# Moving element-wise sums and output scaling between the vector, scalar and GpSimd engines in a two-block MetaFormer kernel

**Profile.** How to read it: one execution, slowest core, us unless ns; L and a number is a source line. 1 busy time by engine, 2 the same in 40 slices (tenths; PEclk the granted TensorE clock), 3 DMA queues, 4 the chain that set the end, 5 groups by cost and what they waited for, 6 DMA issues and landing times.

```text
span 775.9 us, 16916 instructions
## 1 busy us (share of the span) xinstructions
PE 756.9 (98%) x6351; PEld 720.7 (93%) x6351; DVE 682.4 (88%) x1797; ACT 523.3 (67%) x1393; POOL 187.7 (24%) x175
## 2 busy tenths in 40 slices
PE   9999999999999999999999999999999999999984
PEld 4899999999999999999999999999999999999984
DVE  7878889999999899898989989899998989974887
ACT  2667585867759495684948668495775948668571
POOL 4221221412131221312123121321413123121125
PEclk9999999999999999999999999999999999999997
DMA  6000000000000000000001000000100000000004
GB/s 155 1 2 1 3 15 2 16 2 18 1 17 2 17 1 2 16 1 18 16 2 32 1 17 17 18 16 3 32 1 18 16 17 18 1 9 9 5 13 110
DMA packets 29583, 12.82 MB, mean 17 GB/s; under 512 B 28892, under 2 KB 29373, under 8 KB 29502
## 3 DMA queue, kind: packets, MB, share of 16 engines
q1 hardware_dynamic: 29502, 11.74, 6.3%
HBM read 6.92 MB, written 4.82 MB: 15 GB/s over the span
## 4 chain that ended last, share of the span: by engine, by line
PE 86%; DVE 9%; issue 2%; POOL 1%; ACT 1%; DMA 0%; DVEq 0%; POOLq 0%
PE yp L615 30%; PE hp L519 9%; PE hp L520 8%; PE hp L521 8%; PE aux L581 6%; PE aux L536 5%; PE aux L542 4%; PE aux L510 4%; DVE den L1329 2%; PE aux L575 2%; PE aux L576 2%; PE yp L473 2%; PE aux L530 1%; PE aux L562 1%; DVE ln_st L1148 1%
## 5 line engine op out<-in xcount | busy, mean ns | idle before, releaser
L615 PE MATMUL yp<-w2s,h 128*112 128x96 f32 x2688 | 323.2, 260 | 1.6 <-DVE ratio L1332 1.6
L903 ACT ACTIVATE h<-hp 128x448 f32<-128x448 f32 (+1 forms) x384 | 193.6, 504 | 187.9 <-PE hp L521 184.1
L615 PEld LDWEIGHTS yp<-w2s,h 128*112 128x112 f32 x2688 | 304.1, 178 | 6.5 <-DVE ratio L1332 2.7
L1638 POOL TENSOR_TENSOR ln_rstd<-ln_var,minus_half 112x7 f32<-112x7 f32 x63 | 112.0, 1777 | 404.8 <-DVE ln_var L1167 404.8
L519 PE MATMUL hp<-uh,w1h 97*128 97x448 f32 (+1 forms) x384 | 163.2, 425 | 0.0
L1197 DVE SCALAR_TENSOR_TENSOR conv<-xpad,taps,conv 96x784 f32<-96x784 f32 x124 | 127.7, 1030 | 3.9
L520 PE MATMUL hp<-ul,w1h 97*128 97x448 f32 (+1 forms) x384 | 130.9, 341 | 0.0
L521 PE MATMUL hp<-uh,w1l 97*128 97x448 f32 (+1 forms) x384 | 130.5, 340 | 0.0
L914 ACT ACTIVATE part<-yp,gates 112x96 f32<-112x96 f32 x448 | 117.3, 350 | 0.4 <-PE yp L615 0.4
L1278 DVE TENSOR_TENSOR tok<-tok,part 112x384 f32<-112x384 f32 (+1 forms) x128 | 68.6, 536 | 29.9 <-ACT part L914 29.0
L521 PEld LDWEIGHTS hp<-uh,w1l 97*128 97x128 f32 x384 | 72.1, 188 | 3.2
(11 more groups left out here) (196 smaller groups left out, 1182.8 us busy)
## 6 DMA issues: line engine op xcount, KB each, us to landing
tok<-in_x_dram SPq DMA_DIRECT2D x16, 294.0 KB, 3.0
out_dram<-y SPq DMA_DIRECT2D x12, 294.0 KB, 2.9
out_dram<-u SPq DMA_DIRECT2D x2, 294.0 KB, 3.2
w_raw<-in_L_ffn_w_dram SPq DMA_DIRECT2D x1, 576.0 KB
w2s<-in_L_ffn_w_dram SPq DMA_DIRECT2D x1, 576.0 KB, 5.2
kst<-in_const_dram SPq DMA_DIRECT2D x1, 531.0 KB, 4.2
b_raw<-in_L_ffn_b_dram SPq DMA_DIRECT2D x21, 1.5 KB
out_dram<-x SPq DMA_DIRECT2D x1, 294.0 KB, 2.9
```

What stands on the lines that cost most here:

```text
L615: last = mm(yp[seg % 2][0:TP, i * CH:(i + 1) * CH], hbuf[k % 4][:, i * TP:(i + 1) * TP], w2s[:, e, c, :], start=(c == 0 and i == 0), stop= ...
L903: nc.scalar.activation(hbuf[k % 4][:, 0:wd], hp[k % 3][:, 0:wd], ACT.Gelu).then_inc(gelu_done, 1)
L1638: gp.tensor_tensor(rstd[k][:, :], var[k][:, :], minus_half[:, :], ALU.pow).then_inc(rstd_ready[k], once)
```

**Timings so far.**

| | before |
|---|---|
| time, median of 3 runs (lowest to highest) | 778.91 us (777.21 to 779.56) |
| profiled execution: its time, its span | 777.91 us, 775.9 us |
| TensorE (PE) busy | 756.9 us, 98% |
| VectorE (DVE) busy | 682.4 us, 88% |
| ScalarE (ACT) busy | 523.3 us, 67% |
| GpSimd (POOL) busy | 187.7 us, 24% |
| chain that ended last | PE 86%, DVE 9%, issue 2%, POOL 1%, ACT 1% |
| x3's sum on GpSimd (L1670), 15 times | 24.2 us, 1616 ns each |
| output scale on ScalarE (L969), 6 times | 5.2 us, 867 ns each |
| granted TensorE clock | 0.995 of full speed |

**Task.**

```python
x = x + _L0_conv_ref(_ln_c(x), L0_conv_w)
t = _to_tokens(x)
t = t + _L0_ffn_ref(_ln_t(t), L0_ffn_gate_w, ...)
x = _from_tokens(t, x)
x = x + _L1_conv_ref(_ln_c(x))          # "x3" in the kernel: tok + ratio
t = _to_tokens(x)
t = t + _L1_ffn_ref(_ln_t(t), L1_ffn_W1, ...)   # out = x3 + clip(scale * y2)
x = _from_tokens(t, x)
...
# _L1_ffn_ref, for each group of images, after both matrix products:
gamma = jnp.max(jnp.abs(ag))
xq = xq.at[g * gs:(g + 1) * gs].set(jnp.clip(ag * QB / (gamma + EPS), -QB + EPS, QB - EPS))
```

**Change tried.** In the steps, ScalarE no longer scales any output, and VectorE makes outputs i = 0 and 1 as it made i = 2: scale and upper clip in one instruction, lower clip and the sum with x3 in another. The x3 sum of each step moves from GpSimd to VectorE, directly behind the second half of the ratio. GpSimd keeps the reciprocal square roots (`pow`), the gates' stack and its share of the tail, the last x3 sum and three outputs among it. The semaphore counts of `y2_scaled` follow.

```diff
@@ ScalarE, step
-                if doing_m:
-                    for group, i in out_images(n, j, g, steady):
-                        if i < GROUP - 1:
-                            y2_scale(group, i)
@@ VectorE
             def out_shared(group, i):
 
-                if i < GROUP - 1:
-                    dve.wait_ge(y2_scaled, (GROUP - 1) * group + i + 1)
-                    v.tensor_scalar(y2[i][:, :, :], y2[i][:, :, :], CLIP, -CLIP, ALU.min, ALU.max).then_inc(out_steps, 1)
-                else:
-                    image_out(group, i, y2[i], x3[(GROUP * group + i) % X3_SLOTS], out_done[i])
+                image_out(group, i, y2[i], x3[(GROUP * group + i) % X3_SLOTS], out_done[i])
@@ VectorE, step
                 if doing_b:
                     window_ratio(b, (1,))
+                    if b >= X3_SLOTS:
+                        dve.wait_ge(out_done[(b - X3_SLOTS) % GROUP], (b - X3_SLOTS) // GROUP + 1)
+                    dve.wait_ge(x3_steps, X3_DONE * b + X3_DONE)
+                    v.tensor_tensor(x3[b % X3_SLOTS][:, :, :], tok[sb_][:, :, :], ratio[:, :, :], ALU.add).then_inc(x3_ready, 1)
                 if doing_a:
                     low(ul[sa], uh[sa], 0, aux[0], uh_ready, a, ul_ready)
@@ VectorE, tail
-                dve.wait_ge(y2_scaled, (GROUP - 1) * (GROUPS - 2) + GROUP)
+                dve.wait_ge(y2_scaled, GROUP)
@@ GpSimd, step
-                if doing_b:
-                    if b >= X3_SLOTS:
-                        pool.wait_ge(out_done[(b - X3_SLOTS) % GROUP], (b - X3_SLOTS) // GROUP + 1)
-                    pool.wait_ge(x3_steps, X3_DONE * b + X3_DONE)
-                    gp.tensor_tensor(x3[b % X3_SLOTS][:, :, :], tok[sb_][:, :, :], ratio[:, :, :], ALU.add).then_inc(x3_ready, 1)
...
-                if doing_m:
-                    for group, i in out_images(n, j, g, steady):
-                        if i < GROUP - 1:
-                            pool.wait_ge(out_steps, GROUP * group + i + 1)
-                            gp.tensor_tensor(y2[i][:, :, :], y2[i][:, :, :], x3[(GROUP * group + i) % X3_SLOTS][:, :, :], ALU.add).then_inc(out_done[i], 1)
@@ GpSimd, tail
-                    hold(y2_scaled, (GROUP - 1) * (GROUPS - 2) + i + 1)
+                    hold(y2_scaled, i + 1)
```

**Forecast.** The prediction took TensorE, busy 98% of the span, to bound the kernel. Its terms, 1.3 + 1.0 - 0.5 = +1.8 us, gave 780.7 us, range 777.8 to 784.0.

**Effect.** New time over old: 1.0039, so close to no change.

The kernel takes 782.0 us (780.59 to 782.82, 6 runs) against 778.76 us before (777.21 to 779.56, 6 runs): a ratio of 1.0039, 95% interval 1.0029 to 1.0049, so 3.2 us slower. The profiled execution took 782.13 us, with a span of 780.0 us.

A forecast was written before the change was run, and what follows sets the result against it.

The forecast's parts named there:

- its first term: Step 14's first product: xn comes 1.3 us later and already held TensorE for 1.1 us, so 1.3 us lost.
- its second: Five other steps behind a moved output: 0.2 us of loss each, as short idle times and slack take the rest, 1.0 us.
- Its own way to a slower kernel: Each step from the seventh on loses the whole carried delay, six times about 0.9 us, for 784 us.
- TensorE bounds, relief of ScalarE and GpSimd buys almost nothing by itself: Whole kernel: TensorE is busy 98%; ScalarE (67%) and GpSimd (24%) do not hold it, so relieving them buys almost nothing.
- VectorE gains 18 us: VectorE: fifteen x3 sums at 0.86 us, 12.9 us, plus six outputs at 0.86 us each, 5.2 us; together 18 us.
- the x3 sum carries 0.5 us on to xn: VectorE behind the ratio: 0.36 us idle absorbs part of the 0.86 us sum; some 0.5 us is carried to xn.
- step 14 loses 1.3 us, as xn already held TensorE for 1.1 us in it: At xn: carried x3 delay and an output's 0.86 us make xn 1.3 us later, all lost on TensorE.
- the five other steps behind a moved output lose 0.2 us each, 1.0 us: TensorE does not wait for xn there; short idle times and slack take the rest of the delay: 1.0 us lost.
- 0.5 us comes back, as x3 is ready sooner and VectorE waits less for the load and for GpSimd's powers: x3 is ready 0.75 us sooner, the load starts sooner, and VectorE waits less: 0.5 us taken off.
- the tail keeps its split: Tail: its division of work stays as before; no gain or loss entered in the sum.

The follow-up runs named there:

- a swap within the stretch: The changed kernel with one VectorE convolution tap (1.03 us) moved from just ahead of xn to behind it in steps 5, 8, 11, 14: 783.0 us, ratio 1.0059.

**Why the prediction was right, and where its sum was wrong.**

Forecast were 780.7 us, +1.8 us, a range of 777.8 to 784.0, and chances of 0.50 for the same time and 0.40 for slower. Measured were 782.0 us, +3.2 us or 0.39% (0.29 to 0.49%). The direction held, and so did the mechanism, that added work on VectorE makes the normalised xn late and TensorE waits for it. The sum was short by 1.4 us, and that it came as near as this is in part luck: its first term, 1.3 us for one step, rested on a misread row and was 0.6 us too large, its second, 1.0 us for five steps, was 1.8 us too small. Its own way to a slower kernel, each of the six steps losing its whole delay, describes three of the six.

**The main cause.** The six outputs that VectorE now makes by itself stand in a stretch in which VectorE has no gap, and this stretch ends in two operands that TensorE needs at once: the normalised xn of the window ratio and the last convolution tap. Before, xn ended 0.14 us ahead of its matmul in steps 8, 11 and 14, no more than where TensorE does wait for it. After, TensorE waits 1.0 us for it in each of these and 0.3 us in step 15. With the outputs moved alone, the kernel took 781.85 us against 778.4 (+3.5 us); with the x3 sums moved alone, 777.84 us (no loss, interval -0.19% to +0.01%). A scratch sum of 0.86 us put six times on VectorE in the old kernel costs 2.1 us where the outputs stand, and nothing in the middle of the following steps, where VectorE's idle times follow (0.42 and 0.50 us in step 8). What counts is the place on VectorE, not its total and not the relief of the other engines. Of the 1.4 us by which the outputs cost more than the scratch sums, part is that an output takes longer (0.95 against 0.77 us), and the rest is not shown.

**Step "TensorE bounds, relief of ScalarE and GpSimd buys almost nothing by itself": held as to ScalarE, half right as to GpSimd.** Moving the outputs alone relieved both, and the kernel lost in full. But GpSimd's x3 sum had a cost on VectorE that the forecast did not see, told below.

**Step "VectorE gains 18 us": missed by a third.** It gained 12.6 us (682.4 to 695.0). The moved sums cost what the shape's rows said (858 and 859 ns) and the scale with clip 0.56 us, not 0.50, which makes 18.4 us. But the expert sums of 112x288 next to the old x3 sum became shorter, 33.2 us to 28.9 us for the 64 of them. That leaves 14.1 us, and added up instruction by instruction VectorE's time rose by 14.0 us; the busy time rose less, as neighbouring records overlap by up to 0.1 us and busy time counts that once.

**Step "the x3 sum carries 0.5 us on to xn": missed, it carries next to none.** The forecast took the idle 0.36 us as the only cushion and subtracted it from 0.86. In the step that it looked at (635 to 658 us, the one ahead of step 14's first product), VectorE's way from the ratio to xn grew by 1.03 us, 0.95 of it the output's, so 0.08 us is the sum's; with the x3 sums moved alone TensorE waited for xn 0.17 us in one step. In the kernel before, the expert sum behind that idle time took 0.77 us instead of 0.45, since GpSimd was adding x3. That came back, and so did some waits of VectorE for the load into `tok`: 3.9 us before, 1.6 us after, as x3 is ready sooner.

**Step "step 14 loses 1.3 us, as xn already held TensorE for 1.1 us in it": misread.** The row was the total over the span, one wait of 1.1 us, and it lies in the tail, at 745 us. In step 14 no wait was listed; xn ended 0.14 us before the matmul started. The conclusion that all delay is paid there still held, by luck, because there was no slack. But the way to step 14 grew by 0.68 us, not 1.3: 0.94 us was lost at xn and 0.28 us came back at a matmul of the second product.

**Step "the five other steps behind a moved output lose 0.2 us each, 1.0 us": the term that was too small.** They lost 0.92 us (to step 8), 1.35 us (to 11, with 0.40 us at the matmul that reads the maxima of y1), 0.51 us (to 15) and nothing (to 9 and 12): 2.8 us. "TensorE does not wait for xn there" had been taken for slack. A wait of zero says nothing of how much delay may be added: in steps 8 and 11 xn ended 0.14 us ahead of its matmul, in step 15 0.48 us, in steps 9 and 12 1.07 us, and only the last two took the delay for free (0.18 us is left of it). These numbers were in the trace before the change.

**Step "0.5 us comes back, as x3 is ready sooner and VectorE waits less for the load and for GpSimd's powers": the size held, the source did not.** The steps other than 8, 11, 14 and 15 gave 0.4 us back. In the trace that is 0.6 us on the way to step 2, where TensorE waits less at the matmuls of the gates' stack and of the experts' bias, and 0.3 and 0.2 us on the ways to 7 and 10, less 0.4 us each on the ways to 3 and 4, where TensorE now waits for `ul` behind the x3 sum. So the early steps, put at nothing, lost and gained too.

**Step "the tail keeps its split" (counted as nothing): held.** From step 15 to the tail both kernels take 41.9 us.

**What to carry to other kernels.**

Before work is put on an engine that feeds the bottleneck, read for each repetition of the loop how long ahead of its reader each operand is ready, up to the next idle time of the feeding engine, and compare it with the same distance where the reader does wait. Here 0.14 us was no slack and the added time was paid, at 1.07 us a delay of 0.9 us was free, and a list of waits shows zero in both. The same added sum cost 2.1 us ahead of such a deadline and nothing ahead of idle times of the feeding engine, while a swap within the stretch only handed the wait to the next operand in line. When a sum is taken off GpSimd, count also what VectorE's instructions beside it get back.

**What the runs showed of the hardware.**

In this kernel's trace a VectorE sum with both inputs in SBUF does not run beside a GpSimd sum with two inputs in SBUF (SBUF and PSUM are the two memories on the chip in which the kernel's tiles lie). In the kernel before, the expert sum of 112x288 takes 0.45 us alone, and in ten steps, where it starts during GpSimd's x3 sum, 0.62 to 1.16 us. Three of them, with GpSimd's sum ending at 222.85, 637.54 and 728.76 us, end at 223.17, 637.86 and 729.08 us: 0.32 us behind it each time, wherever they started. Five others do the same. The last two started just before GpSimd's sum ended (at 267.24 and 359.39 us, against 267.28 and 359.43) and end 0.31 us behind GpSimd's next instruction, which also has two inputs. GpSimd's sum takes 1.61 to 1.63 us in all these cases, so it is not slowed. VectorE's `ul` (one input in PSUM, 1.02 us for two) keeps its time beside the x3 sum, and the maxima (one input, 0.96 us) keep theirs beside GpSimd's output sums.

The Trainium skill, in "SBUF — State Buffer", section "Who interferes with whom", says that the pair of ports that VectorE and GpSimd share is an exclusive lock, and that a VectorE instruction with two SBUF inputs contends with a GpSimd instruction that reads SBUF. This case's trace agrees: the ten ends above lie 0.31 to 0.32 us behind the end of an instruction on GpSimd.

The Trainium skill, in "GPSIMD Engine Reference", section "Engine selection", has element-wise work of two inputs on GpSimd at about twice VectorE's time. This case's trace agrees for 112x672, with 1616 ns against 858 ns. That price decided nothing here: with the x3 sums alone on the faster engine the kernel kept its time (777.84 against 778.4 us), and GpSimd was busy for 24% of the span; the output's place on VectorE did.
